# Selector sums of a recommendation tower taken eight tiles at a time

## The diff under test

The sums of two groups are issued together, two slots after the last slot of the second; the additional lag of the first group of each z_ps bank is gone. `prod` has six entries (five before), `unit_prod` three (four before).

```diff
-PROD_RING = 5
-UNIT_PROD_RING = 4
+PROD_RING = 6
+UNIT_PROD_RING = 3
 SUM_LAG = 4
+SUM_GROUPS = 2
@@ def sum_groups(place):
-                while next_group < GROUPS and place >= SLOT_TILES * (
-                        slots_through_group(next_group) + SUM_LAG - GROUP_SLOTS
-                        + GROUP_SLOTS * (next_group % Z_GROUPS == 0)):
-                    sum_group(next_group)
-                    next_group += 1
+                while next_group + SUM_GROUPS <= GROUPS and place >= SLOT_TILES * (
+                        slots_through_group(next_group + SUM_GROUPS - 1) + SUM_LAG - GROUP_SLOTS):
+                    for _ in range(SUM_GROUPS):
+                        sum_group(next_group)
+                        next_group += 1
```

## The program it belongs to

```python
e = jnp.stack([tbl_f[ids[:, f]] for f in range(40)], axis=1)     # 512 x 40 x 64
viW = jnp.einsum('bpd,pde->bpe', e[:, i_idx, :], W)              # 780 pairs
z = jnp.einsum('bpe,bpe->bp', viW, e[:, j_idx, :])               # 512 x 780
h = jnp.concatenate([z, dense_ctx], axis=1)
h = jnp.maximum(h @ W_top1 + b_top1, 0.0)
h = jnp.maximum(h @ W_top2 + b_top2, 0.0)
y = h @ W_top3
```

## The kernel as it stood

| what | value |
| --- | --- |
| time, median of 3 runs | 398.12 us |
| profiled execution, span | 396.4 us |
| TensorE busy | 341.1 us (86%) |
| VectorE busy | 321.1 us (81%) |
| GpSimd busy | 287.5 us (73%) |
| ScalarE busy | 206.4 us (52%) |
| selector matmuls (L939) | 576, busy 78.3 us |
| products into `prod` (L734) | 144, busy 169.9 us |
| idle time of TensorE ahead of L911, for L734 | 6.5 us |

### One profiled run, no edit

One profiled execution on the slowest core, in us unless ns is written; L12 is line 12 of the kernel. 1 busy time (PEld: TensorE's weight loads), 2 busy tenths in 40 slices (PEclk: granted clock), 3 DMA queues, 4 the chain that ended last, 5 costly groups with the idle time before them and its releaser, 6 DMA issues. The chain is left out here.

```text
span 396.4 us, 5976 instructions
## 1 busy us (share of the span) xinstructions
PE 341.1 (86%) x1568; PEld 188.3 (48%) x1568; DVE 321.1 (81%) x940; ACT 206.4 (52%) x1029; POOL 287.5 (73%) x245
## 2 busy tenths in 40 slices
PE   0569839595798899979999998998999999989997
PEld 0346415252355455535555555564455545544532
DVE  4796856767498999989878899998999999987740
ACT  1535303122644658558574767757775747860022
POOL 6897777777788897989798897698877698720000
PEclk9969987979798999989999999999999999999999
DMA  7753581414120625253326154043262325300000
GB/s 194 205 130 77 135 258 27 107 47 109 44 67 21 172 66 129 61 125 100 92 59 165 29 153 112 23 131 95 68 160 58 77 76 139 106 3 0 0 2 0
DMA packets 16764, 35.89 MB, mean 91 GB/s; under 512 B 5605, under 2 KB 6117, under 8 KB 16730
## 3 DMA queue, kind: packets, MB, share of 16 engines
q1 hardware_dynamic: 12122, 30.77, 29.7%
q0 software_dynamic: 4608, 4.73, 5.4%
HBM read 35.48 MB, written 0.00 MB: 90 GB/s over the span
## 5 line engine op out<-in xcount | busy, mean ns | idle before, releaser
L734 DVE TENSOR_TENSOR prod<-u_ps,partner 128x1024 f32<-128x1024 f32 x144 | 169.9, 1215 | 13.0 <-issue 7.5
L535 POOL DMA_INDIRECT gathered<-in_tbl,ids_sb x112 | 110.5, 987 | 32.7 <-issue 31.9
L911 PE MATMUL u_ps<-mover,w_high 128*128 128x512 f32 x288 | 126.4, 439 | 7.3 <-DVE prod L734 6.5
L912 PE MATMUL u_ps<-mover,w_low 128*128 128x512 f32 x288 | 116.1, 403 | 0.0
L678 ACT ACTIVATE unit_prod<-unit_prod 128x64 f32<-128x64 f32 x448 | 107.6, 243 | 2.9 <-DVE unit_prod L749 2.8
L566 POOL TENSOR_TENSOR w_low<-w_raw,w_high 128x1024 fp32r<-128x1024 f32 x40 | 95.1, 2397 | 7.8 <-ACT w_high L624 7.2
L678 ACT ACTIVATION_READ_ACCUMULATOR unit_prod<-unit_prod 128x1 f32 x448 | 84.4, 188 | 0.0
L939 PE MATMUL z_ps<-prod,selector 128*32 128x512 f32 x576 | 78.3, 619 | 0.2 <-DVE prod L734 0.2
L911 PEld LDWEIGHTS u_ps<-mover,w_high 128*128 128x128 f32 x288 | 56.0, 194 | 44.7 <-issue 14.9
L624 ACT CAST w_high<-w_raw 128x1024 fp32r<-128x1024 f32 x50 | 52.2, 1044 | 45.5 <-PE u_ps L927 25.8
L755 DVE SCALAR_TENSOR_TENSOR u_ps<-u_ps,octet 128x64 f32<-128x64 f32 x336 | 62.1, 260 | 9.3 <-PE u_ps L927 9.1
(11 more groups left out here) (52 smaller groups left out, 228.4 us busy)
## 6 DMA issues: line engine op xcount, KB each, us to landing
w_raw<-in_w_pairs SPq DMA_DIRECT2D x100, 256.0 KB, 3.9
w_sb<-in_w SPq DMA_DIRECT2D x1, 1792.0 KB, 8.4
gathered<-in_tbl,ids_sb POOLq DMA_INDIRECT x112, 2.4
z_sb<-in_ids_t SPq DMA_DIRECT2D x4, 256.0 KB
z_sb<-in_tbl SPq DMA_DIRECT2D x4, 224.0 KB
octet<-in_tbl,ids_sb POOLq DMA_INDIRECT x32, 3.6
gathered<-in_w SPq DMA_DIRECT2D x1, 512.0 KB, 4.7
z_sb<-in_tbl SPq DMA_DIRECT2D x4, 26.0 KB
```

The lines of the kernel that those rows point to most:

```text
L535: nc.gpsimd.indirect_dma_start(out=to, out_offset=None, in_=tables[q], in_offset=bass.IndirectOffsetOnAxis(ap=ids_sb[:, bt, q:q + 1], axis=0),
L734: nc.vector.tensor_tensor(prod[:, n % PROD_RING, :, :], u_ps[:, u:u + SLOT_TILES, :], by, ALU.mult).then_inc(prod_ready, 1)
L911: nc.tensor.matmul(out, high, mover[:, mover_slot(i), :], start=True, stop=False)
L912: last = nc.tensor.matmul(out, low, mover[:, mover_slot(i), :], start=False, stop=True)
```

## Expected

TensorE was taken to bound the middle, VectorE close behind. Merging 36 pairs at 0.27 us saves 9.7 us, 7.5 us of it where TensorE bounds; about half was expected to arrive: 394 us, range 387 to 401.

## On the chip

The kernel now needs 1.8% more time.

The changed kernel took 402.73 us (median of 4 runs, 402.34 to 403.32), the kernel before 398.88 us beside it (4 runs, 393.63 to 400.79). The ratio is 1.018, with a 95% interval of 1.014 to 1.023: slower by 1.8%. None of the 30 runs of the kernel before on record took longer than 400.79 us.

The account below looks back on a forecast made before the run.

Parts of the forecast that it names:

- no change as the likeliest outcome: Whole kernel: a time within 2% of the kernel before, given a chance of 0.67.
- TensorE saves 0.27 us for each merged pair: Selector blocks: each merged pair drops one turn between full-width and narrow matmuls, saving 0.27 us; 9.7 us for 36 pairs.
- TensorE sets the pace, VectorE follows with some 10% of slack: From 100 to 300 us TensorE is busy 91.74 and 96.23 us of each 100, VectorE 89.26 and 89.91.
- Running four product slots without a pause makes TensorE meet full slots more often, which eats half of the gain: At three u_ps banks TensorE more often meets one VectorE has not left; about half of 7.5 us arrives.
- If slower, then because VectorE waits for a free unit entry, about 404 us: Unit ring: VectorE waits for an entry, TensorE then for u_ps; about 404 us; chance 0.09 over 2% slower.
- The six-entry product ring covers the later sum: Product ring: six entries just cover the later sum of a pair's first group; no size given.
- No transfer and no other engine is nearer its limit: Middle of the run: only TensorE, with VectorE close behind, bounds it, so shortening TensorE's work should shorten the run.

## Review

### Why the prediction was wrong

The prediction was 394 us, 387 to 401, with no change as the likeliest outcome. The measured time is 402.73 us, 1.8% slower with an interval of 1.4 to 2.3%.

The main cause: a merged selector block occupies TensorE for 1.92 us where a single one took 1.07 us, and u_ps holds only three slots for VectorE. Counted from the moment at which TensorE may fill the third slot, VectorE has 3.5 us of work, and TensorE needs 4.2 us until the slot behind a merged block is ready (3.3 us with a single block). So VectorE stands still for 0.87 us or more behind 23 of the 30 merged blocks that follow its first unit slot. In two long stretches it had been busy for 94 and 95% of the time, and could not make up for that: they became 7.15 us longer together. Between them, where it had been busy for 88%, the same work took 0.41 us less than before.

- *TensorE saves 0.27 us for each merged pair.* Right, and a little low. In the changed kernel a pair costs 2.06 us (from 253.67, the last matmul ahead of the block, to 256.19, the second behind it, less two pitches of 0.23 us), against twice 1.19 us: 0.32 us saved. The count was a little high: the traces have 70 blocks before, two of them already double, and 37 after, so 33 turns went and not 36. The busy time of all selector matmuls fell from 78.3 to 71.0 us.
- *TensorE sets the pace, VectorE follows with some 10% of slack.* This step failed. The 10% was an average over 100 us. From slot 46 to 88 and from 132 to 180 VectorE was busy for 60.80 of 64.55 us and 68.05 of 71.31 us, TensorE for 60.44 and 67.84 us: neither leads, and 3.5 us of VectorE's work is all that separates the two engines at most. Between these two stretches TensorE did lead, with 97% against 88%. A saving on TensorE alone had little to give where neither leads: with the selector matmuls over half the columns, in single sums, TensorE was busy for 4.07 and 5.85 us less there, and the stretches became 1.16 and 2.67 us shorter.
- *Running four product slots without a pause makes TensorE meet full slots more often, which eats half of the gain.* This was half of the mechanism, and its price, about 4 of 7.5 us, was too low: the two stretches lost 7.15 us in place of gaining. TensorE did wait more for VectorE's unit sums (12.3 us ahead of those matmuls, 4.2 us before), but that alone costs nothing while VectorE works on. The other half was left out: behind the pause comes a block twice as long, in which nothing is made for VectorE. The size of the block was priced as a sum of TensorE's time and never held against the depth of the buffer.
- *If slower, then because VectorE waits for a free unit entry, about 404 us.* The time came near by luck, the mechanism was wrong: the changed kernel shows no wait of VectorE for an engine that empties the unit ring, and with the two ring sizes alone the kernel took 395.58 us beside 396.64 us (ratio 1.000, 0.995 to 1.004).
- *The six-entry product ring covers the later sum.* Right: with both rings changed and all sums two slots later, but single, the ratio is 0.999 (0.994 to 1.003). Some first groups are summed later still in the change, but the changed kernel shows no wait of VectorE for a selector sum.
- *No transfer and no other engine is nearer its limit.* Right by the averages, but GpSimd, busy for 85% of the middle, was close behind: with VectorE made lighter and merged sums TensorE waited 3.1 us for it once.

The length of the block was tested with the merging and the places of the sums kept. With the selector matmuls over half the columns a merged block takes 1.07 us, and merged and single sums take 387.37 and 387.05 us; VectorE's idle time behind one and the same block falls from 0.88 to 0.03 us. (Half the columns also lighten TensorE's whole work; but behind that block TensorE's start on the third slot is set by VectorE with either width.) With VectorE made lighter by one long sum in place of eight short ones in its own unit slots, merged and single sums take 389.40 and 389.12 us: the penalty is gone there too. But TensorE's saving still does not appear in the time; 3.1 us of that is a wait for GpSimd, and why the rest is missing stays open.

The Trainium skill, "Perfetto Trace Analysis", section "Optimization Strategy", says that the same gap repeating on the engine that should be saturated can mean too little SBUF or PSUM for the next tile. The trace agrees: an idle time of 0.87 us or more recurs on VectorE behind 23 of 30 merged sums. The Trainium skill, "PSUM — Partial Sum Buffer", section "Specifications (TRN2)", gives eight banks for each partition; the kernel's u_ps takes six, z_ps and t_ps one each, so no bank was free to deepen the ring for the longer block. No run here tried another depth.

### What to carry to other kernels

When work of one engine is bunched to save its switching cost, hold the length of the bunch against what the buffer behind it stores for the next engine, not only against the engine's own total: here three slots held 3.5 us, a block of 1.07 us just fitted and one of 1.92 us did not. Read the slack of the second engine from windows cut at the same pieces of work, since an average over a long window hid that it had only 5 to 6% where it mattered. Here, with both engines busy for 94 to 95% of such stretches and three slots between them, less work on one of them bought little: 28 us less of TensorE's busy time (sums over half the columns) made the kernel 2.2% faster, 28 us less of VectorE's (one long sum for eight short ones) 1.7%. And a block that was 0.85 us longer cost more than the 0.32 us that it saved.

### What was not expected of the hardware

Eight selector matmuls, two for each of four blocks of 32 rows of z_ps, take 1.07 us at 512 columns, and sixteen take 1.92 us: the second eight add 0.85 us, so about 0.2 us of a block does not grow with its length (an estimate from these two). At 256 columns eight take 0.64 us and sixteen 1.07 us: the second eight add 0.43 us, and the same 0.2 us is left.
